# x turned in 32x32 squares by VectorE in the first graph layer, its rows loaded in pieces of 32 features

## The chip, the cores and the metric

One core of one Trainium2 chip runs the whole kernel. The time is the device time of one execution in microseconds; the span is that from the first to the last instruction of the profiled execution. Engines: PE is TensorE's matrix products (PEld its weight loads), DVE is VectorE, ACT ScalarE, POOL GpSimd, SP SyncE. SP and ACT each issue DMAs to a queue of their own: SP's is q1 in the profile, ACT's q10.

## The reference

Two graph layers with a residual and a layer norm around each, all in float32, on 10000 nodes with 128 features:

```python
def _L0_gnn_ref(user_feat, item_feat, adj, W_item, b_item, W_user, b_user):
    h = item_feat @ W_item.T + b_item
    b = user_feat @ W_user.T + b_user
    return jax.nn.relu(adj @ h + b)

def _L1_gnn_ref(h, adj, W, a):
    Wh = h @ W
    e = jax.nn.leaky_relu(Wh @ a[:128] + (Wh @ a[128:]).T, negative_slope=0.2)
    attention = jax.nn.softmax(jnp.where(adj > 0, e, NEG_INF), axis=1)
    return jax.nn.elu(attention @ Wh)

x = _layernorm(x + _L0_gnn_ref(x, item_feat, adj, W_item, b_item, W_user, b_user))
x = _layernorm(x + _L1_gnn_ref(x, adj, W, a))
```

adj is 10000 x 10000 and mostly zero. The change touches the first layer only: there x is needed with its features on the partitions, once as the moving operand of `W_user` and once as the residual.

## The kernel before, in words

**Setup.** PE turns the item features and multiplies them by W_item; the result h (79 steps of 128 nodes) stays in SBUF as the weights of the first layer's products.

**First layer.** The users (rows of adj) go in 20 blocks: 19 of IB = 512 rows and a last one of TAIL = 272, held in TW = 288 columns. `blocks` lets every engine run the same order: blocks 0, 1, 2, then a loop of two, then block NB = 19. In a block, the items go in NC = 10 chunks of 8 steps (the last has 7). adj's rows are loaded so that each partition quarter a of 32 partitions holds 32 users, with columns of its own (BASE[a]); a block has 10 load units u of 2 MB, in 5 slots of `area_r`. Of every unit SP loads quarters 0 and 1 and ACT quarters 2 and 3 (`load_adjacency`, L273 to L292), 512 KB a DMA; each load waits until DVE has turned what was in its slot. DVE turns 32x32 squares of a unit into `adj_t` (`half_transposed`, L587 to L598), two halves a chunk, double buffered by chunk: half 0 waits until PE has contracted the chunk two before, and ACT has read it. PE multiplies (`contract`, L496 to L522, products at L514): 8 steps a chunk, each two instructions, into the accumulator `acc1[par]` of 512 columns. ACT takes the sign of each chunk for a mask (L944), which DVE packs to bits (`pack1`, `pack2`, `pack3`, L662 to L682) and ACT stores.

**What goes with x.** SP's `load_x` (L312 to L322) brings the 512 rows of x of block k into `x_in` as 4 tiles of 128 rows by 128 features, in two DMAs, ahead of the adjacency units of the block (for block 0 ahead of units 2 to 4, L330). It waits for `x_turned`, which says that the block before has been read. PE transposes the four tiles into the bank `ps_x` at the head of `contract` (L498 to L503). ACT copies the bank to `x_t` (`x_copied`, L964 to L968), in its chunk 3 (in block 0 at once), after `residual_added` of the block before. PE multiplies it by W_user at the head of chunk 4 (L510 to L512), as part of the same accumulation. After the block ACT adds the bias and takes the relu (L962), DVE adds `x_t` to it in its chunk 2 of the next block (`residual`, L600 to L602), PE gets rows and scores from it (L486, L494), and DVE makes the layer norm from those (L607 to L658) in its chunks 4 to 6.

**The order of the work** is written out by hand: for DVE in `transposes` (L697 to L726), where the half transposes of chunk c stand between the packing of the chunks before; for PE in `contract`; for ACT in `layer1` (L992 to L1014); for SP in `block_loads` (L334). Each engine executes its own list in that order.

**Second layer.** 10 blocks of 1024 users; DVE makes the attention weights from the stored masks (L842), PE multiplies (L554, L555). The change does not touch it.

Of the kernel before, what the change touches and what calls it, by code (L numbers as in the profile page):

```python
# [12 lines left out]
P = 128  # L13
D = 128
Q = 32
A = P // Q
IB = 512
TPB = IB // P
# [9 lines left out]
def resnorm_two_graph_layers(nc, x, adj, item, w_item, b_item, w_user, b_user, w_att, a_att, out):  # L28
# [34 lines left out]
    with ExitStack() as ctx:  # L63
# [38 lines left out]
        x_in = area_s[:, 0, :].rearrange("p (t d) -> p t d", d=D)  # L102
# [42 lines left out]
        ps_x, ps_z, ps_tst = banks[2], banks[3:5], banks[5]  # L145
# [32 lines left out]
        x_turned_sb = sem("x_turned_sb")  # L178
# [124 lines left out]
        def _(sp):  # L303
# [8 lines left out]
            def load_x(k, width):  # L312
                if not is_first(k):
                    sp.wait_ge(x_turned, k)
                if width == IB:
                    rows = x[bass.ds(k * IB, IB), :].rearrange("(t p) d -> p t d", p=P)
                    for t in (0, TPB // 2):
                        sp.dma_start(x_in[:, t:t + TPB // 2, :], rows[:, t:t + TPB // 2, :]).then_inc(x_loaded, 16)
                else:
                    full = TAIL // P  # L320
                    sp.dma_start(x_in[:, 0:full, :], x[NB * IB:NB * IB + full * P, :].rearrange("(t p) d -> p t d", p=P)).then_inc(x_loaded, 16)
                    sp.dma_start(x_in[0:TAIL - full * P, full, :], x[NB * IB + full * P:N, :]).then_inc(x_loaded, 16)  # L322
# [123 lines left out]
        def _(pe):  # L446
# [49 lines left out]
            def contract(k, par, width, first):  # L496
                live = width if width == IB else TAIL
                pe.wait_ge(x_loaded, 32 * (k + 1))  # L498
                if not first:
                    pe.wait_ge(x_turned_sb, k)  # L500
                for t, m in (tiles_of(width) if width == IB else tiles_of(TAIL)):
                    mm = nc.tensor.transpose(ps_x[:, t * P:t * P + m], x_in[0:m, t, :], z_right[0:m, 0:m])  # L502
                mm.then_inc(x_turned, 1)  # L503
                for c in range(NC):
# [5 lines left out]
                    if c == 4:  # L510
                        pe.wait_ge(x_turned_sb, k + 1)
                        nc.tensor.matmul(acc1[par][:, 0:live], w_t[:, 1, :], x_t[:, 0:live], start=False, stop=False)  # L512
# [66 lines left out]
        def _(dve):  # L579
# [20 lines left out]
            def residual(k, width):  # L600
                dve.wait_ge(relu_done, k + 1)
                nc.vector.tensor_tensor(yz[:, 0:width], yz[:, 0:width], x_t[:, 0:width], ALU.add).then_inc(residual_added, 1)  # L602

# [93 lines left out]
            def transposes(k, par, width, first):  # L697
                for c in range(NC):
# [12 lines left out]
                    if first and c == 1:  # L711
                        dve.wait_ge(setup_products, 1)
                        nc.vector.scalar_tensor_tensor(out=z_right[:, D:TZ], in0=ps_setup[0][:, 0:2], scalar=-1.0 / D, in1=w_ts[:, :],
                                                       op0=ALU.mult, op1=ALU.add)
                        nc.vector.tensor_copy(w_fin[:, 0:D], ps_setup[1][:, 0:D])
                        nc.vector.tensor_copy(w_fin[:, D:OD], ident[:, P - 1:P]).then_inc(z_right_made, 1)
                    if not first:
                        if c == 2:
                            residual(k - 1, IB)
# [197 lines left out]
        def _(act):  # L917
# [46 lines left out]
            def x_copied(k, live):  # L964
                act.wait_ge(x_turned, k + 1)
                if not is_first(k):
                    act.wait_ge(residual_added, k)
                nc.scalar.copy(x_t[:, 0:live], ps_x[:, 0:live]).then_inc(x_turned_sb, 1)  # L968

# [22 lines left out]
            def layer1(k, par, width, first, nxt=IB):  # L992
                live = width if width == IB else TAIL
                if first:
                    x_copied(k, live)
                for c in range(NC):
# [3 lines left out]
                    if not first:  # L1000
# [4 lines left out]
                        if c == 3:  # L1005
                            x_copied(k, live)
# [160 lines left out]
```

## Time and profile before

| | before |
|---|---|
| runs | 2808.75, 2807.31, 2807.78 us (median 2807.78) |
| profiled execution | 2806.64 us, span 2804.9 us |
| mean granted PE clock | 0.993 |
| PE busy | 2757.1 us |
| DVE busy | 2427.5 us |
| ACT busy | 898.5 us |
| moved by DMA | 468.18 MB in 309589 packets |

The profiled execution is one of its own, with 1.7 us outside its span. The first layer's blocks begin on PE at 55.56 us and end before 1430 us, the second layer's products begin at 1443.92 us. How to read the lines: a timeline gives start, length, engine, line, operation, tiles, shape and count of merged instructions, and in brackets the idle time of the engine before them with what ended it. Groups give busy time and the mean of one. A matmul's end is modelled and overlaps the next one's start, so what it costs is read from the starts. A wait that was ended by "issue" was ended by nothing that the profile shows. In the list of a DMA window, the share of a queue is the time that its packets took, over 16 DMA engines; packets of one engine overlap, so shares above 100% occur.

### The profile page before, as it was taken

What the parts mean: (1) busy time and instruction counts of PE and PEld (TensorE: products, weight loads), DVE (VectorE), ACT (ScalarE), POOL (GpSimd) and SP (SyncE); (2) the same over time, 40 slices, a digit from 0 to 9 for tenths busy, and PEclk for the clock granted to TensorE, in tenths of its full rate; (3) what the DMA queues carried; (4) which work ended last, traced back from release to release, by engine and by line L of the source; (5) the groups of instructions that cost most, each with busy time, mean ns of one, the idle gap of its engine ahead of it and who ended that gap; (6) DMA issues with size and microseconds to landing.
All of it is one profiled execution on the core that took longest, in us unless ns stands there. A gap on an engine that the chain in (4) does not pass through costs nothing.

```text
span 2804.9 us, 22893 instructions
## 1 busy us (share of the span) xinstructions
PE 2757.1 (98%) x7034; PEld 1291.7 (46%) x7034; DVE 2427.5 (87%) x2634; ACT 898.5 (32%) x730; POOL 3.5 (0%) x33
## 2 busy tenths in 40 slices
PE   7999999999999999999989999999999999999997
PEld 5444444444444444444544444444444444444454
DVE  3888888888888888888889898989898989898987
ACT  2555555555555555555550010101010101010111
POOL 0000000000000000000000000000000000000000
PEclk9999999999999999999999999999999999999999
DMA  9999999999999999999890000000000001010000
GB/s 240 326 310 324 301 312 314 311 311 312 313 313 314 310 315 310 316 308 323 257 242 0 19 15 19 16 19 15 19 16 18 27 7 34 0 34 0 16 8 14
DMA packets 309589, 468.18 MB, mean 167 GB/s; under 512 B 17176, under 2 KB 144152, under 8 KB 309400
## 3 DMA queue, kind: packets, MB, share of 16 engines
q1 hardware_dynamic: 171304, 239.32, 29.7%
q10 hardware_dynamic: 138224, 228.15, 26.8%
q8 instruction: 26, 0.43, 0.1%
q14 instruction: 35, 0.29, 0.0%
HBM read 443.85 MB, written 23.55 MB: 167 GB/s over the span
## 4 chain that ended last, share of the span: by engine, by line
PE 96%; DMA 2%; DVE 1%; issue 0%; ACTq 0%; ACT 0%; SPq 0%; DVEq 0%
PE bank L514 46%; PE bank L554 24%; PE bank L555 23%; DMA area_r<-in_adj_dram 1%; PE bank L512 1%; PE bank L486 1%; PE bank L542 1%; DMA area_p<-in_L_gnn_item_feat_dram 1%; DVE adj_t L598 0%; PE bank L502 0%; PE bank L462 0%; ACTq L292 0%; DMA s_scratch<-ts_row 0%; PE bank L454 0%; DMA b_user_col<-in_L_gnn_b_user_dram 0%
## 5 line engine op out<-in xcount | busy, mean ns | idle before, releaser
L514 PE MATMUL bank<-adj_t,area_h 128*128 128x512 f32 (+1 forms) x3160 | 1338.7, 583 | 1.7 <-DVE adj_t L598 1.7
L598 DVE STREAM_TRANSPOSE adj_t<-area_r 128x2048 f32<-128x2048 f32 (+3 forms) x400 | 893.1, 2233 | 198.2 <-PE bank L514 100.8
L842 DVE SCALAR_TENSOR_TENSOR adj_t<-area_r,c_col,area_h 128x1024 f32<-128x1024 uint8 (+2 forms) x790 | 953.9, 1255 | 105.6 <-PE bank L555 104.3
L514 PEld LDWEIGHTS bank<-adj_t,area_h 128*128 128x128 f32 x3160 | 597.7, 191 | 706.1 <-issue 696.9
L944 ACT ACTIVATE mask_out<-adj_t 128x4096 uint8<-128x4096 f32 (+1 forms) x200 | 700.1, 3501 | 640.0 <-DVE packing L666 371.0
L554 PE MATMUL bank<-adj_t,area_r 128*128 128x512 f32 x1580 | 808.9, 594 | 9.0 <-DVE adj_t L842 9.0
L555 PE MATMUL bank<-adj_t,area_r 128*128 128x512 f32 (+1 forms) x1580 | 776.5, 573 | 0.0
L555 PEld LDWEIGHTS bank<-adj_t,area_r 128*128 128x128 f32 x1580 | 301.4, 191 | 377.8 <-issue 377.8
L554 PEld LDWEIGHTS bank<-adj_t,area_r 128*128 128x128 f32 x1580 | 300.3, 191 | 350.6 <-issue 323.0
L775 DVE TENSOR_TENSOR area_h<-area_p,bit_of 128x2048 uint32<-128x2048 uint32 (+1 forms) x100 | 220.8, 2208 | 0.0
L1077 ACT COPY area_h<-bank 128x512 f32<-128x512 f32 x10 | 5.8, 585 | 469.3 <-PE bank L555 469.3
L666 DVE SCALAR_TENSOR_TENSOR packing<-mask_out 128x512 uint32<-128x512 uint32 (+1 forms) x200 | 133.9, 669 | 3.1 <-ACT mask_out L944 3.0
L1095 ACT ACTIVATE area_h<-area_h,den 128x128 f32<-128x128 f32 x72 | 22.0, 388 | 168.4 <-DVE area_h L794 168.4
L672 DVE SCALAR_TENSOR_TENSOR packing<-packing 128x256 uint32<-128x256 uint32 (+1 forms) x200 | 75.4, 377 | 0.0
L1103 ACT ACT_TABLE_LOAD x9 | 11.5, 1283 | 149.9 <-DVE mv L815 149.8
L1109 ACT ACTIVATE area_s<-area_h,mean_r,rstd_o 128x128 f32<-128x128 f32 x72 | 28.7, 481 | 95.6 <-DVE mean_r L823 95.6
L681 DVE SCALAR_TENSOR_TENSOR packed<-packing 128x128 uint32<-128x128 uint32 (+1 forms) x200 | 49.3, 247 | 0.0
L1086 ACT COPY den<-bank 128x3 f32<-128x3 f32 (+1 forms) x27 | 2.6, 170 | 112.2 <-PE bank L542 112.2
L692 DVE TENSOR_TENSOR area_h<-bank,b_item_row 128x512 f32<-128x512 f32 (+1 forms) x20 | 12.6, 674 | 25.9 <-PE bank L462 25.9
L1040 ACT ACT_TABLE_LOAD x8 | 10.3, 1283 | 58.5 <-DVE area_r L751 56.4
L646 DVE TENSOR_SCALAR area_s<-bank,mv,rstd_o 128x128 f32<-128x128 f32 (+1 forms) x79 | 27.0, 403 | 0.3
L462 PE MATMUL bank<-w_t,area_p 128*128 128x128 f32 x158 | 23.5, 314 | 2.5 <-ACT area_p L934 2.5
(123 smaller groups left out, 485.2 us busy)
## 6 DMA issues: line engine op xcount, KB each, us to landing
area_r<-in_adj_dram SPq DMA_DIRECT2D x312, 512.0 KB, 10.7
area_r<-in_adj_dram ACTq DMA_DIRECT2D x312, 512.0 KB, 11.0
area_r<-in_adj_dram SPq DMA_DIRECT2D x78, 480.0 KB, 8.9
area_r<-in_adj_dram ACTq DMA_DIRECT2D x78, 480.0 KB, 8.9
mask_scratch<-packed ACTq DMA_DIRECT2D x40, 320.0 KB, 9.2
area_p<-mask_scratch SPq DMA_DIRECT2D x20, 640.0 KB, 6.1
x_scratch<-area_s ACTq DMA_DIRECT2D x20, 256.0 KB, 8.3
area_h<-x_scratch SPq DMA_DIRECT2D x10, 512.0 KB, 4.0
```

The source lines that it names most:

```text
L486: mm = nc.tensor.matmul(ps_z[t // 2][0:m, (t % 2) * TZ:(t % 2 + 1) * TZ], yz[:, t * P:t * P + m], z_right[:, :], start=True, stop=True)
L514: mm = nc.tensor.matmul(acc1[par][:, 0:live], h[:, c * SPC + s, :], adj_t[:, c % 2, s * width:s * width + live], start=(c == 0 and s == 0) ...
L554: nc.tensor.matmul(acc2[par][0][:, 0:IB], awh[:, b, :], prob[:, slot, 0:IB], start=b == 0, stop=b == STEPS - 1)
L555: nc.tensor.matmul(acc2[par][1][:, 0:width - IB], awh[:, b, :], prob[:, slot, IB:width], start=b == 0, stop=b == STEPS - 1).then_inc(step_ ...
L598: nc.vector.transpose(dst, src).then_inc(half_turned, 1)
L666: nc.vector.scalar_tensor_tensor(out=packs[:, 0:4, 0:w], in0=m[:, 0:4, :], scalar=4, in1=m[:, 4:8, :], op0=ALU.logical_shift_left, op1=ALU ...
L672: nc.vector.scalar_tensor_tensor(out=packs[:, 4:6, 0:w], in0=packs[:, 0:2, 0:w], scalar=2, in1=packs[:, 2:4, 0:w], op0=ALU.logical_shift_l ...
L681: nc.vector.scalar_tensor_tensor(out=packed[:, c // HC, at:at + w], in0=packs[:, 4, 0:w], scalar=1, in1=packs[:, 5, 0:w], op0=ALU.logical_ ...
L775: nc.vector.tensor_tensor(unpacked[:, c % 2, 0:n, 0:w], packed_in[:, par, c, None, 0:w].to_broadcast([P, n, w]), bit_of[:, 0:n, None].to_b ...
L842: nc.vector.scalar_tensor_tensor(out=prob[:, n, 0:width], in0=lhs, scalar=c_col[:, b:b + 1], in1=unpacked[:, c % 2, n, 0:width // 4].bitca ...
L944: nc.scalar.activation(mask_out[:, c % 2, 0:w], adj_t[:, c % 2, 0:w], ACT.Sign).then_inc(mask_made, 1)
L1109: last = nc.scalar.activation(o_out[0:m, t, :], quot[0:m, t * D:(t + 1) * D], ACT.Identity, bias=mean_r[0:m, t:t + 1], scale=rstd_o[0:m, t ...
```

## The change

`load_x` brings x with four DMAs, one for each group a of 32 features: partitions 32a to 32a + 31 get, for each of 16 row blocks b, 32 rows (one on each partition) of those 32 features, so each contiguous piece is 32 floats. With that, one transpose in 32x32 squares over all of `x_in` gives `x_t` with features on the partitions. DVE does it (`x_transposed`) in its chunk 2, straight into `x_t`, behind `residual` of the block before. The four PE transposes, the bank `ps_x`, ACT's copy and the semaphore `x_turned_sb` go; `x_turned` is now raised by DVE, and both PE (at chunk 4) and SP (before the next load) wait for it. For the last block 256 rows come as 8 row blocks and 16 rows by themselves, in 8 DMAs.

```diff
--- before.py
+++ after.py
@@ -99,7 +99,7 @@
         item_in = area_p[:, 0:3 * SPC * D].rearrange("p (b s d) -> p b s d", b=3, d=D)
         item_t = area_p[:, 3 * SPC * D:5 * SPC * D].rearrange("p (b w) -> p b w", b=2)
         area_s = sb("area_s", [P, 4, IB])
-        x_in = area_s[:, 0, :].rearrange("p (t d) -> p t d", d=D)
+        x_in = area_s[:, 0, :]
         x_t, yz = area_s[:, 1, :], area_s[:, 2, :]
         x1_rows = area_s[:, 3, :].rearrange("p (t d) -> p t d", d=D)
         o_out = area_s[:, 0:2, :].rearrange("p b (t d) -> p (b t) d", d=D)
@@ -142,7 +142,7 @@
 
         banks = [ctx.enter_context(nc.psum_tensor(f"bank{i}", [P, IB], F32)) for i in range(8)]
         acc1 = banks[0:2]
-        ps_x, ps_z, ps_tst = banks[2], banks[3:5], banks[5]
+        ps_z, ps_tst = banks[3:5], banks[5]
         item_banks = (banks[4:6], banks[2:4])
         h_banks = (banks[0:2], banks[6:8])
         ps_setup = banks[6:8]
@@ -175,7 +175,6 @@
         masks_stored = [sem("masks_stored0"), sem("masks_stored1")]
         x_loaded = sem("x_loaded")
         x_turned = sem("x_turned")
-        x_turned_sb = sem("x_turned_sb")
         relu_done = sem("relu_done")
         residual_added = sem("residual_added")
         z_rows_ready = sem("z_rows_ready")
@@ -312,14 +311,19 @@
             def load_x(k, width):
                 if not is_first(k):
                     sp.wait_ge(x_turned, k)
-                if width == IB:
-                    rows = x[bass.ds(k * IB, IB), :].rearrange("(t p) d -> p t d", p=P)
-                    for t in (0, TPB // 2):
-                        sp.dma_start(x_in[:, t:t + TPB // 2, :], rows[:, t:t + TPB // 2, :]).then_inc(x_loaded, 16)
-                else:
-                    full = TAIL // P
-                    sp.dma_start(x_in[:, 0:full, :], x[NB * IB:NB * IB + full * P, :].rearrange("(t p) d -> p t d", p=P)).then_inc(x_loaded, 16)
-                    sp.dma_start(x_in[0:TAIL - full * P, full, :], x[NB * IB + full * P:N, :]).then_inc(x_loaded, 16)
+
+                blocks_in = x_in.rearrange("p (b f) -> p b f", f=Q)
+                for a in range(A):
+                    cols = slice(a * Q, (a + 1) * Q)
+                    if width == IB:
+                        src = x[bass.ds(k * IB, IB), cols].rearrange("(b i) f -> i b f", i=Q)
+                        sp.dma_start(blocks_in[a * Q:(a + 1) * Q, :, :], src).then_inc(x_loaded, 16)
+                    else:
+                        full = TAIL // Q
+                        src = x[NB * IB:NB * IB + full * Q, cols].rearrange("(b i) f -> i b f", i=Q)
+                        sp.dma_start(blocks_in[a * Q:(a + 1) * Q, 0:full, :], src).then_inc(x_loaded, 16)
+                        rest = TAIL - full * Q
+                        sp.dma_start(blocks_in[a * Q:a * Q + rest, full, :], x[N - rest:N, cols]).then_inc(x_loaded, 16)
 
             for c in range(1, NC):
                 load_item(sp, c, (0, 1))
@@ -495,12 +499,6 @@
 
             def contract(k, par, width, first):
                 live = width if width == IB else TAIL
-                pe.wait_ge(x_loaded, 32 * (k + 1))
-                if not first:
-                    pe.wait_ge(x_turned_sb, k)
-                for t, m in (tiles_of(width) if width == IB else tiles_of(TAIL)):
-                    mm = nc.tensor.transpose(ps_x[:, t * P:t * P + m], x_in[0:m, t, :], z_right[0:m, 0:m])
-                mm.then_inc(x_turned, 1)
                 for c in range(NC):
                     if first and c == 0:
                         pe.wait_ge(h_cleared, 2)
@@ -508,7 +506,7 @@
                     if c == 0 and not (isinstance(k, int) and k < 2):
                         pe.wait_ge(relu_done, k - 1)
                     if c == 4:
-                        pe.wait_ge(x_turned_sb, k + 1)
+                        pe.wait_ge(x_turned, k + 1)
                         nc.tensor.matmul(acc1[par][:, 0:live], w_t[:, 1, :], x_t[:, 0:live], start=False, stop=False)
                     for s in range(steps_of(c)):
                         mm = nc.tensor.matmul(acc1[par][:, 0:live], h[:, c * SPC + s, :],
@@ -601,6 +599,12 @@
                 dve.wait_ge(relu_done, k + 1)
                 nc.vector.tensor_tensor(yz[:, 0:width], yz[:, 0:width], x_t[:, 0:width], ALU.add).then_inc(residual_added, 1)
 
+            def x_transposed(k, width):
+                dve.wait_ge(x_loaded, (4 if width == IB else 8) * 16 + 64 * k)
+                if not is_first(k):
+                    dve.wait_ge(residual_added, k)
+                nc.vector.transpose(x_t[:, 0:width], x_in[:, 0:width]).then_inc(x_turned, 1)
+
             def z_of(t):
                 return ps_z[t // 2], (t % 2) * TZ
 
@@ -714,9 +718,11 @@
                                                        op0=ALU.mult, op1=ALU.add)
                         nc.vector.tensor_copy(w_fin[:, 0:D], ps_setup[1][:, 0:D])
                         nc.vector.tensor_copy(w_fin[:, D:OD], ident[:, P - 1:P]).then_inc(z_right_made, 1)
+                    if not first and c == 2:
+                        residual(k - 1, IB)
+                    if c == 2:
+                        x_transposed(k, width)
                     if not first:
-                        if c == 2:
-                            residual(k - 1, IB)
                         if c == 4:
                             row_stats1(k - 1, IB)
                         if c == 5:
@@ -961,12 +967,6 @@
                     act.wait_ge(z_rows_ready, k)
                 nc.scalar.activation(yz[:, 0:width], acc1[par][:, 0:width], ACT.Relu, bias=b_user_col[:, 0:1]).then_inc(relu_done, 1)
 
-            def x_copied(k, live):
-                act.wait_ge(x_turned, k + 1)
-                if not is_first(k):
-                    act.wait_ge(residual_added, k)
-                nc.scalar.copy(x_t[:, 0:live], ps_x[:, 0:live]).then_inc(x_turned_sb, 1)
-
             def deviations(k, width):
                 nt = len(tiles_of(width))
                 act.wait_ge(norm1_moments, k + 1)
@@ -990,9 +990,6 @@
                 act.dma_start(s_dram[:, bass.ds(k * IB, IB)].rearrange("o (t p) -> (o t) p", p=P), ts_row[TPB:2 * TPB, :]).then_inc(s_stored_dram, 16)
 
             def layer1(k, par, width, first, nxt=IB):
-                live = width if width == IB else TAIL
-                if first:
-                    x_copied(k, live)
                 for c in range(NC):
                     if c % 2 == 1:
                         loads_ahead(k, c, nxt)
@@ -1002,8 +999,6 @@
                             relu(k - 1, 1 - par, IB)
                         if c == 1:
                             store_masks(k - 1, 1)
-                        if c == 3:
-                            x_copied(k, live)
                         if c == 4:
                             deviations(k - 1, IB)
                         if c == 6:
```

## Rows read from the trace of the kernel before

**Rows 1.** The page of the kernel before: busy time, and the chain by engine

```profile
PE 2757.1 (98%) x7034; PEld 1291.7 (46%) x7034; DVE 2427.5 (87%) x2634; ACT 898.5 (32%) x730; POOL 3.5 (0%) x33
...
PE 96%; DMA 2%; DVE 1%; issue 0%; ACTq 0%; ACT 0%; SPq 0%; DVEq 0%
```

**Rows 2.** Windows: length; busy of PE, PEld, DVE, ACT, POOL; PE clock, DMA share, GB/s

```profile
47.00:56.00 9.00, 7.28 (x65) 7.09 (x64) 6.79 (x8) 2.04 (x4) 0.00 (x0) 0.99 1.08 203
56.00:60.00 4.00, 4.00 (x8) 1.92 (x8) 3.36 (x2) 2.15 (x2) 0.00 (x0) 0.60 1.05 313
...
100.00:1385.00 1285.00, 1285.00 (x3169) 581.95 (x3168) 1094.02 (x1241) 682.73 (x257) 0.00 (x0) 1.00 1.04 311
```

**Rows 3.** Waits (us, times, longest): DVE's from 100 to 1385 us; SP's, whole span

```profile
DVE adj_t L598 <- PE bank L514: 97.1, 108, 1.9
...
SPq L292 <- DVE adj_t L598: 1131.6, 182, 16.0
```

**Rows 4.** Timeline of PE at a block boundary (start, length, line, tiles, shape, count)

```profile
758.82 0.60 PE L502 MATMUL bank<-z_right,area_s 128*128 128x128 f32 x4
759.26 16.05 PE L514 MATMUL bank<-adj_t,area_h 128*128 128x512 f32 x37
```

**Rows 5.** Timeline of DVE in the same two blocks (in brackets: idle before it)

```profile
703.09 2.31 DVE L598 STREAM_TRANSPOSE adj_t<-area_r 128x2048 f32<-128x2048 f32 x1 [0.59 <-PE bank L514]
...
710.01 2.31 DVE L598 STREAM_TRANSPOSE adj_t<-area_r 128x2048 f32<-128x2048 f32 x1 [1.31 <-issue]
...
753.01 2.31 DVE L598 STREAM_TRANSPOSE adj_t<-area_r 128x2048 f32<-128x2048 f32 x1 [1.90 <-PE bank L514]
...
755.55 2.30 DVE L598 STREAM_TRANSPOSE adj_t<-area_r 128x2048 f32<-128x2048 f32 x1
```

**Rows 6.** Groups by line and shape: busy us, mean ns of one, idle time before

```profile
L598 DVE STREAM_TRANSPOSE adj_t<-area_r 128x2048 f32<-128x2048 f32 x351 | 809.2, 2306 | 175.2 <-issue 91.5 <-PE bank L514 77.8 <-DMA area_r<-in_adj_dram 4.8
...
L598 DVE STREAM_TRANSPOSE adj_t<-area_r 128x256 f32<-128x256 f32 x9 | 3.9, 434 | 0.0
```

**Rows 7.** Timelines of the last block: DVE at chunk 2, PE at chunk 6

```profile
1394.32 2.31 DVE L598 STREAM_TRANSPOSE adj_t<-area_r 128x2048 f32<-128x2048 f32 x1 [0.79 <-issue]
...
1414.40 7.79 PE L514 MATMUL bank<-adj_t,area_h 128*128 128x272 f32 x32 [0.49 <-DVE adj_t L598]
```

**Rows 8.** SP's issue of x; packets in 1432.5:1433, 1430.5:1431, 44:45, 728:729; landing from 722.6

```profile
721.26 1.15 SPq L318 DMA_DIRECT2D area_s<-in_x_dram  x2
...
DMA packets 119, 0.02 MB, mean 33 GB/s; under 512 B 108, under 2 KB 119, under 8 KB 119
q1 hardware_dynamic: 119, 0.02, 21.8%
...
DMA packets 185, 0.09 MB, mean 189 GB/s; under 512 B 0, under 2 KB 185, under 8 KB 185
...
DMA packets 562, 0.27 MB, mean 269 GB/s; under 512 B 37, under 2 KB 562, under 8 KB 562
...
q1 hardware_dynamic: 93, 0.05, 30.1%
...
area_r<-in_adj_dram SPq DMA_DIRECT2D x2, 512.0 KB, 10.7
```

**Rows 9.** The start: timelines of PE, DVE, ACT's queue; packets in 53 to 56

```profile
55.56 0.86 PE L502 MATMUL bank<-z_right,area_s 128*128 128x128 f32 x4
56.21 15.37 PE L514 MATMUL bank<-adj_t,area_h 128*128 128x512 f32 x32
72.79 14.00 PE L514 MATMUL bank<-adj_t,area_h 128*128 128x512 f32 x32 [1.21 <-DVE adj_t L598]
...
70.42 2.31 DVE L598 STREAM_TRANSPOSE adj_t<-area_r 128x2048 f32<-128x2048 f32 x1 [2.99 <-DMA area_r<-in_adj_dram]
...
51.22 6.58 ACTq L292 DMA_DIRECT2D area_r<-in_adj_dram  x4
...
q1 hardware_dynamic: 319, 0.61, 106.3%
```

## The prediction

> **What bounds the kernel now.** The page's head first [rows 1]: PE is busy 98% of the span of 2804.9 us, and the chain that ended last is 96% PE. The reader is to see that VectorE (DVE) is busy at 87% too: no bound by its mean, but it can become one locally. The windows next [rows 2]: from 100 to 1385 us PE is busy all 1285.00 us, at full clock. The waits of that stretch say the same from the other side [rows 3]: DVE waits 97.1 us for PE at L598, PE waits for no engine but its own weight loads, which overlap products, and nobody waits for a DMA. So over the 18 block boundaries in it PE alone sets the pace, and whatever leaves PE is gained, as long as nothing else comes later than now. Two stretches differ. In the last block PE waits for DVE [rows 7]; at the start the adjacency pieces come late and PE stops for them [rows 9].
>
> **What leaves PE.** PE's timeline over a boundary [rows 4]: the transposes L502 start at 758.82, the next L514 at 759.26. Products follow each other at a fixed step, so L514 would have started at 758.82: four transposes cost 0.44 us, though the row shows 0.60 (their ends overlap the next products). Nothing hides them. Blocks 1 to 18: 18 x 0.44 = 7.9 us. Would PE run into a wait instead? The tightest place is the boundary itself: DVE ends the transposes of the new chunk 0 at 755.55 + 2.30 = 757.85 [rows 5], 0.97 us before 758.82, when PE will ask for it. But that DVE work was released by PE's progress (753.01, idle 1.90 behind L514), so it shifts along with PE and the margin stays.
>
> **ScalarE** loses one copy a block from an engine that is busy 32% and not on the chain [rows 1]: worth nothing. The bank that comes free is used by nobody.
>
> **VectorE** gains one transpose in squares of 128x512 a block. The same instruction took 2306 ns at 128x2048 and 434 ns at 128x256 [rows 6]: 1.045 ns an element more, so 434 + 256 x 1.045 = 700 ns, an estimate; 0.47 us for the last block's 288 columns. Ahead of it DVE waits for its own addition L602 to end, between 0 and 0.2 us, for which no row stands here; I take 0.1. It stands behind L602 in chunk 2, and queued behind it is L598 of chunk 3, which PE needs. There DVE sat idle 0.59 us before 703.09 and 1.31 us before 710.01 [rows 5]. So chunk 3's transposes start some 0.2 us late and chunk 4's are on time; PE has over 1 us in hand at chunk 3. Cost nothing; the cover is 1.9 us of idle time. With the cover gone, 0.7 us a block would be 12.6 us.
>
> **The last block** is the exception [rows 7]. DVE starts its chunk 2 at 1394.32, released by PE's chunk 0, and from there works without a gap until PE has waited 0.49 us for it at 1414.40. PE's chunk 0 now comes 0.47 us earlier, and DVE carries 0.47 + 0.1 us more: even. The last block gains 0 (-0.2 to +0.2).
>
> **SP's queue.** load_x(k) issues 4 DMAs for 2 (8 for 2 in the tail), at some 0.5 us each (1.15 us for 2 at 721.26 [rows 8]): +1 us a block on a queue that waits 1131.6 us for free slots [rows 3], so nothing. It now waits for DVE's x_turned instead of PE's; DVE raises that for the block before just ahead of 703.09, and SP comes to it at 721.26: no new stop. Queued behind it are the adjacency units; the first, issued at 722.7, is used at 753.01.
>
> **The transfer itself** is the unknown. 256 KB a block come as 512 packets of 512 B now and then as 2048 of 128 B: 1536 more, 96 for each of 16 DMA engines. No row shows 128 B packets in a full stream. Lower bound: 119 packets, 108 of them under 512 B, took a 21.8% share of 0.5 us: 0.218 x 16 x 500 / 119 = 14.7 ns of an engine each. Upper bound: 512 B packets of one queue, 185 in 0.5 us: 16 x 500 / 185 = 43 ns. Between: small packets from two queues, 562 in 1 us: 28.5 ns [rows 8]. I take 28.5, since the pieces are smaller than the upper row's but stream as they do: 96 x 28.5 ns = 2.7 us of DMA time more a block (1.4 to 4.2).
>
> In steady blocks this is hidden, though by a margin that must be named. While ACT's queue is full, packets of the two queues alternate: from 728 to 729 q1 moved 93 small ones. At that rate 2048 take 22 us instead of 5.5, 16.5 us more. SP's next unit, issued at 722.7, landed 10.7 us later [rows 8]; 722.7 + 10.7 + 16.5 = 749.9 is still before 753.01. Cost 0.
>
> **At the start it is not hidden.** SP issues x(0) ahead of adjacency units 2 to 4. DVE turns unit 3 at 70.42 after 2.99 us idle for the DMA, and PE stops 1.21 us before 72.79 for it [rows 9]. The late quarters are ACT's, issued from 51.22, and four issues took 6.58 us: they were held up. The queue list of 53 to 56 us has q1 (SP) with 319 packets and no line for q10 (ACT), though ACT has issued. I read this as SP's backlog going first. Then everything behind x(0) moves by 2.7 us, and with it PE's chunk 2. Bounds: 0, if ACT's queue does not depend on it, and 4.2. The 56.21 - 55.56 = 0.65 us that PE's transposes took in this block only lengthen the stop, to 1.21 + 0.65 + 2.7 = 4.6 us. A pause can lower the clock: after 47 to 56 us, where PE is busy 7.28 of 9, the granted clock in 56 to 60 is 0.60, a mix of the 1.2 and 2.4 GHz levels, worth 4 x 0.4 = 1.6 us [rows 2]. No row holds one stop of 4.6 us; I take half, 0.8 us (0 to 1.6).
>
> **The sum.** -7.9 + 2.7 + 0.8 = -4.4 us. Against the profiled execution, 2806.64 us (span 2804.9 and 1.7 around it): 2802.2. The median of the runs is 1.1 us higher, 2807.78, so 2803.4 for the median.
>
> **A rule that speaks against the change.** The Trainium skill (DMA: Bandwidth & Descriptors, Specifications) gives 512 B as the least transfer for line rate and says that below it the DMA engine does a read-modify-write. No row here shows it in a full stream; the 14.7 ns row speaks against it, weakly, as that stream was thin. By that rule the sum would be that of the second rival below.
>
> **Rivals.**
> 1. No loss at the start: ACT's quarters do not wait for SP's, or the pieces slip in between. For: nothing in the rows says that one queue's packets must wait for the other's. Against: q10's silence. Time: 2807.8 - 7.9 = 2799.9. Chance 0.28.
> 2. A piece costs double, 57 ns: 2048 x 57 / 16 = 7.3 us, against 512 x 28.5 / 16 = 0.9 now, so 6.4 us more at the start, still hidden later. -7.9 + 6.4 + 0.8 = -0.7: 2807.1. Chance 0.15.
> 3. The DMA becomes the bound; this ends on the other side. SP's queue moves 10 units of 512 packets a block; at 93 a us, the rate while both queues are full [rows 8], 55.0 us. Beside them x may take 14.7 us before the new block of 69.7 us is full: that is the point. At the same alternating rate it takes 22: 77.0 us a block, 6.9 more than the 70.1 of now, 18 x 6.9 = 124 us: 2932. Just above the point it is a few us, about 2815. For: the DMA share is 1.04 over the whole steady part [rows 2]. Against: alternation ends when ACT's four DMAs are through, and 562 small packets can go in 1 us. Chance 0.08.
> 4. DVE comes late for chunk 3 after all (a longer transpose, a long wait): 0.7 us a block on PE: -7.9 + 12.6 + 3.5 = +8.2: 2816.0. Against: 1.9 us of idle time. Chance 0.04.
> 5. The transposes' removal gains nothing, as PE then waits for chunk 0 of the next block. Only the start's 3.5 us remain: 2811.3. Against: the 0.97 us. Chance 0.03.
>
> **The numbers.** A measurement of this kernel can tell about 0.2%, 5.6 us, from no change. The forecast has the last 0.42 and a range of its own from 2801.3 (1.4 at the start, clock kept) to 2805.7 (4.2 and 1.6). Faster by over 5.6 us (below 2802.2): rival 1 nearly whole, 0.27, and 0.13 of the forecast (cheap pieces): 0.40. Slower by over 5.6 us (above 2813.4): rivals 3 and 4 and a start worse than any bound, 0.14. Within: 0.46. The range goes from 2799.2 (rival 1 less the runs' spread) over the forecast and rival 2 up to rival 5, 2811.5; rivals 3 and 4 are left out.
>
> **What would show it.** PE: no L502, products of a chunk recurring after 69.67 us instead of 70.11, no idle time from 100 to 1385 us. DVE: 20 more transposes of about 700 ns, less idle before chunk 3. Start: units 2 and 3 landing 2 to 4 us later and PE's stop before chunk 2 at 4 to 5 us, perhaps with a lower clock behind it; if the stop is under 2 us, rival 1 holds. Packets under 512 B up by some 40,000. It would be wrong if DVE waited for DMA in steady blocks (rival 3), PE for L598 at chunk 3 (rival 4), or chunks still recurred after 70.1 us without transposes (rival 5).

## The result, and the profile after

| | before | after |
|---|---|---|
| median of 12 runs each | 2808.12 us | 2801.51 us (2798.41 to 2806.8) |
| ratio after/before, with its 95% interval | | 0.9975 [0.9968, 0.9982] |
| profiled execution | 2806.64 us, span 2804.9 | 2799.53 us, span 2797.5 |

The kernel became faster by 6.6 us by the medians, by 5.1 to 9.0 us by the interval (0.0018 and 0.0032 of 2808.12). The sum had said -4.4, the forecast 2803.4. The medians lie on the side of "faster by over 5.6 us" (chance 0.40), but the interval reaches across that bound into "within" (0.46), so the result does not part the two. From profile to profile the span is 7.4 us shorter, and that difference can be read piece by piece. In the experiments below, one run of e1_pieces_only (2935.28 us, granted clock 0.942) and one of b1_act_early (3250.13 us, 0.847) fell into a slower state and are left out.

The page of the kernel after, beside [rows 1]: busy time, the chain by engine, and the packets.

```profile
PE 2746.7 (98%) x6955; PEld 1280.3 (46%) x6955; DVE 2439.3 (87%) x2654; ACT 889.2 (32%) x710; POOL 3.5 (0%) x33
...
PE 96%; DMA 2%; DVE 1%; ACTq 0%; issue 0%; ACT 0%; SPq 0%; DVEq 0%
...
DMA packets 340292, 468.18 MB, mean 167 GB/s; under 512 B 57880, under 2 KB 174856, under 8 KB 340104
```

PE has 79 instructions fewer, DVE 20 more, ACT 20 fewer; the chain has kept its shares. 340292 - 309589 = 30703 packets more are the 20 blocks of x with about 1536 more each. Under 512 B there are 57880 for 17176 before, 40704 more, as forecast ("some 40,000").

**The steady part.** The window of the kernel after that answers to the last of [rows 2]:

```profile
100.00:1378.00 1278.00, 1278.00 (x3099) 573.96 (x3099) 1105.63 (x1261) 674.86 (x239) 0.00 (x0) 1.00 1.04 313
```

DVE's waits from 100 to 1378 us, for [rows 3]:

```profile
DVE adj_t L596 <- PE bank L512: 86.2, 90, 1.9
DVE adj_t L596 <- issue: 78.2, 68, 2.0
```

Two pieces of its chain of waits (start, length, what), one block apart:

```profile
255.19 33.48 PE bank L512 x78
...
324.86 33.48 PE bank L512 x78
```

PE (products now at L512) is busy all the 1278 us, at full clock, and a block recurs after 324.86 - 255.19 = 69.67 us. DVE still waits for PE, 10.9 us less than before in all. Nobody waits for a DMA.

DVE's timeline of chunks 2 and 3 of a block, where [rows 5] stood for before:

```profile
699.38 0.71 DVE L606 STREAM_TRANSPOSE area_s<-area_s 128x512 f32<-128x512 f32 x1
700.02 2.27 DVE L596 STREAM_TRANSPOSE adj_t<-area_r 128x2048 f32<-128x2048 f32 x1
...
702.51 2.31 DVE L596 STREAM_TRANSPOSE adj_t<-area_r 128x2048 f32<-128x2048 f32 x1
...
706.79 2.31 DVE L596 STREAM_TRANSPOSE adj_t<-area_r 128x2048 f32<-128x2048 f32 x1 [1.20 <-issue]
```

The new transpose took 711 ns (estimate 700). The idle 0.59 us before chunk 3 is gone, and before chunk 4 it is 1.20 us instead of 1.31: two chunks later DVE has nearly caught up.

**The last block** ([rows 7]). PE stops before chunk 6, in its timeline:

```profile
1407.02 7.79 PE L512 MATMUL bank<-adj_t,area_h 128*128 128x272 f32 x32 [0.86 <-DVE adj_t L596]
```

0.86 us instead of 0.49: of the 0.47 us that PE gained at this boundary, 0.37 go back.

**The start** ([rows 9]). PE's timeline of the kernel after:

```profile
55.52 13.90 PE L512 MATMUL bank<-adj_t,area_h 128*128 128x512 f32 x32
72.05 15.48 PE L512 MATMUL bank<-adj_t,area_h 128*128 128x512 f32 x32 [2.63 <-DVE adj_t L596]
87.36 1.02 PE L510 MATMUL bank<-area_s,w_t 128*128 128x512 f32 x2
```

SP's timeline, the issues of x(0) and x(1):

```profile
39.57 5.29 SPq L320 DMA_DIRECT2D area_s<-in_x_dram  x4
...
90.79 10.21 SPq L320 DMA_DIRECT2D area_s<-in_x_dram  x4
```

Its windows, columns as in [rows 2]; the clock stands third from the end:

```profile
56.00:60.00 4.00, 4.00 (x11) 1.85 (x10) 3.32 (x2) 2.91 (x1) 0.00 (x0) 1.00 1.04 312
...
71.00:76.00 5.00, 3.96 (x6) 1.90 (x7) 4.75 (x6) 4.89 (x2) 0.00 (x0) 0.66 1.07 340
```

The multiplication by W_user comes at 87.36 instead of 86.63. So the account of the span, by the starts of instructions, is: start +0.7, nineteen boundaries -8.5 (PE runs from 88.22 to 1393.65, 1305.43 us, for 1313.92 before), last block +0.4 (from there to PE's last rows of the layer, which start at 1422.85 for 1430.22). The sum is -7.4, which is the whole of it: what comes behind takes 1374.65 us in this profile and 1374.68 in that of before.

### The profile page after: what moved, and what is told of

It reads as the page before. It is cut to its first block, busy times and chain, and to the rows that moved or that the text cites. A ratio compares the mean times of both kernels' runs of the same rounds, so it can differ in the third digit from the quotient of the medians.

```text
span 2797.5 us, 22810 instructions
## 1 busy us (share of the span) xinstructions
PE 2746.7 (98%) x6955; PEld 1280.3 (46%) x6955; DVE 2439.3 (87%) x2654; ACT 889.2 (32%) x710; POOL 3.5 (0%) x33
## 2 busy tenths in 40 slices
DMA packets 340292, 468.18 MB, mean 167 GB/s; under 512 B 57880, under 2 KB 174856, under 8 KB 340104
## 4 chain that ended last, share of the span: by engine, by line
PE 96%; DMA 2%; DVE 1%; ACTq 0%; issue 0%; ACT 0%; SPq 0%; DVEq 0%
PE bank L512 46%; PE bank L552 24%; PE bank L553 23%; DMA area_r<-in_adj_dram 1%; PE bank L510 1%; PE bank L490 1%; PE bank L540 1%; DMA area_p<-in_L_gnn_item_feat_dram 1%; DVE adj_t L596 0%; ACTq L291 0%; PE bank L466 0%; DMA area_r<-s_scratch 0%; PE bank L458 0%; DMA b_user_col<-in_L_gnn_b_user_dram 0%; DMA s_scratch<-ts_row 0%
## 5 line engine op out<-in xcount | busy, mean ns | idle before, releaser
L512 PE MATMUL bank<-adj_t,area_h 128*128 128x512 f32 (+1 forms) x3160 | 1335.4, 583 | 3.5 <-DVE adj_t L596 3.5
L512 PEld LDWEIGHTS bank<-adj_t,area_h 128*128 128x128 f32 x3160 | 597.8, 190 | 718.3 <-issue 707.3
```

The lines of the kernel that those rows point to most:

```text
L512: mm = nc.tensor.matmul(acc1[par][:, 0:live], h[:, c * SPC + s, :], adj_t[:, c % 2, s * width:s * width + live], start=(c == 0 and s == 0) ...
```

## The experiments

| run | what it is | median us (runs) | ratio to before [95%] |
|---|---|---|---|
| after_again | the changed kernel, again | 2800.3 (5) | 0.9967 [0.9955, 0.998] |
| e1_pieces_only | before, x in pieces | 2807.43 (11) | 0.9993 [0.9984, 1.0002] |
| e2_whole_rows | after, x in whole rows | 2803.21 (11) | 0.9975 [0.9967, 0.9984] |
| e3_pe_back | after, four PE transposes a block put back | 2809.68 (11) | 1.0003 [0.9994, 1.0011] |
| c1_x_behind | after, x behind two adjacency units | 2799.06 (7) | 0.997 [0.9959, 0.9981] |
| e4_x0_late | after, x(0) behind units 2 to 4 | 2812.74 (11) | 1.0013 [1.0004, 1.0022] |
| b1_act_early | after, ACT's first late units earlier | 2798.41 (5) | 0.9964 [0.9952, 0.9977] |
| b3_all | c1, e4 and b1 together | 2807.75 (11) | 0.9997 [0.9988, 1.0006] |
| b4_best | c1 and b1 together | 2796.34 (5) | 0.9955 [0.9941, 0.9969] |
| e5_rows_late | e4 with whole rows | 2806.13 (1) | |
| p2_pieces | after, pieces of 16 features | 2818.71 (1) | |
| d5_dve | after, x turned five times | 2813.89 (1) | |

The medians of before beside them were 2809.57 (29 runs) for the first four, 2808.69 (25) for the next four, 2808.0 (9) for the last four. The last three kernels ran once each, so they have no interval, and what is said of them is read from their traces.

### The parts of the change: again, pieces alone, whole rows, PE's work back

The changed kernel with no edit:

> The changed kernel once more, as the measure for the three kernels beside it. Theory A (all of the gain is PE's: 18 boundaries x 0.44 us = 7.9, the small pieces cost nothing on the path, the start differs by the clock alone): about 7 us below the kernel before, block period on PE 69.67 us. Rival B (the pieces cost some 3.5 us at the start, as the prediction had it, and something else gives it back): the same time, so this run alone does not tell them apart.

The kernel before, with the `load_x` of the kernel after, and PE's transposes left as they are:

```diff
-        for t in (0, TPB // 2):
-            sp.dma_start(x_in[:, t:t + TPB // 2, :], rows[:, t:t + TPB // 2, :]).then_inc(x_loaded, 16)
+        for a in range(A):
+            src = x[bass.ds(k * IB, IB), cols].rearrange("(b i) f -> i b f", i=Q)
+            sp.dma_start(blocks_in[a * Q:(a + 1) * Q, :, :], src).then_inc(x_loaded, 16)
```

> The kernel before with one thing of the change: x comes in pieces of 32 features per partition quarter (4 DMAs of 128 B pieces); PE still transposes and ACT still copies. What is transposed is then x in another arrangement, so the output is not the reference's. Theory A: within 1 us of the kernel before, block period 70.11 us, PE's stop before its third chunk within 1 us of 1.2. Rival B: 3 to 4 us slower than before, with a stop of about 4 us there.

The kernel after, with the `load_x` of the kernel before:

> The changed kernel with x loaded in whole rows of 512 B, as before the change; DVE still turns it in squares, so the arrangement of x is not the reference's. Theory A: within 1 us of the changed kernel. Rival B: 3 to 4 us faster than the changed kernel, near 2798.

The kernel after, with four transposes of the identity into the free bank at the head of `contract`:

```diff
+                for t, m in (tiles_of(width) if width == IB else tiles_of(TAIL)):
+                    nc.tensor.transpose(banks[2][:, t * P:t * P + m], ident[0:m, :], ident[0:m, 0:m])
```

> The changed kernel with four PE transposes put back at the head of each block (of the identity, into a bank nobody reads), waiting for nothing. Theory A: 18 x 0.44 + 0.5 = 8.4 us slower than the changed kernel, about 1 us above the kernel before; block period 70.11 us. If the gain came from the waits and copies that went with the transposes, it stays: the time of the changed kernel.

**Measured.** With PE's transposes back the gain is gone, 1.0003; with whole rows it is there, 0.9975; with the pieces alone nothing is to be told from no change, 0.9993; the 3 to 4 us that the rival expected of them lie outside its interval, which ends at 1.0002. In the traces the same: e3_pe_back recurs after 70.11 us and needs 1313.91 us from 89.71 to 1403.62, e2_whole_rows needs 1305.43. So 8.5 us are the price of PE's transposes and nothing else's, and the gain is theirs. The last block's stop tells DVE's part: 0.49 us in e1_pieces_only, as before, 0.86 to 0.87 in the three kernels beside it, in which DVE turns x.

**The start.** Had the pieces made everything behind x(0) later, unit 3 would be turned late where x comes in pieces. DVE turned it at 69.68 (after), 70.17 (after_again), 69.01 (e1), 71.00 (e3) with pieces, and at 70.42 (before) and 70.94 (e2) with whole rows: the pieces made nothing late. What unit 3 does follow is ScalarE's (ACT's) own issue. ACT's timeline of the kernel after, where [rows 9] has 51.22 and 6.58 for before:

```profile
51.19 5.85 ACTq L291 DMA_DIRECT2D area_r<-in_adj_dram  x4
```

| | x | ACT's four issues: start, held | unit 3 turned | from that start |
|---|---|---|---|---|
| before | whole rows | 51.22, 6.58 | 70.42 | 19.20 |
| e2_whole_rows | whole rows | 51.82, 6.71 | 70.94 | 19.12 |
| after | pieces | 51.19, 5.85 | 69.68 | 18.49 |
| after_again | pieces | 51.49, 5.88 | 70.17 | 18.68 |
| e1_pieces_only | pieces | 50.76, 5.79 | 69.01 | 18.25 |
| e3_pe_back | pieces | 52.60, 5.82 | 71.00 | 18.40 |

In pieces ACT is held 0.7 to 0.9 us less, and unit 3 comes 0.4 to 1.0 us sooner behind ACT's issue; the forecast had the opposite sign. These are single executions. SP issues its first units behind x 4 us later in pieces (44.90 for 40.65), which may leave ACT's packets more room, but no run here varies that alone.

Besides this, how early PE finished chunks 0 and 1, and where a stretch at the lower clock fell, differ. PE's timeline of e1_pieces_only:

```profile
55.53 13.90 PE L519 MATMUL bank<-adj_t,area_h 128*128 128x512 f32 x32
71.38 14.00 PE L519 MATMUL bank<-adj_t,area_h 128*128 128x512 f32 x32 [1.95 <-DVE adj_t L603]
```

And of e2_whole_rows:

```profile
55.93 13.90 PE L509 MATMUL bank<-adj_t,area_h 128*128 128x512 f32 x32
73.31 15.70 PE L509 MATMUL bank<-adj_t,area_h 128*128 128x512 f32 x32 [3.48 <-DVE adj_t L593]
```

32 products take 13.9 us at full clock. In before [rows 9] and in after_again the slower 15.4 to 15.6 us came ahead of the stop, which absorbed them: PE would have waited anyway. In after, e2 and e3 they came behind it and cost about 1.5 us; in e1 and c1_x_behind the clock did not fall. What decides between the three isn't settled here.

**A wait that nobody had forecast** shows in after_again and e1_pieces_only. DVE's timeline of after_again:

```profile
121.83 2.31 DVE L596 STREAM_TRANSPOSE adj_t<-area_r 128x2048 f32<-128x2048 f32 x1 [1.84 <-DMA area_r<-in_adj_dram]
...
126.55 2.31 DVE L596 STREAM_TRANSPOSE adj_t<-area_r 128x2048 f32<-128x2048 f32 x1 [2.10 <-DMA area_r<-in_adj_dram]
```

Its PE:

```profile
128.92 20.87 PE L512 MATMUL bank<-adj_t,area_h 128*128 128x512 f32 x48 [1.18 <-DVE adj_t L596]
```

Its SP:

```profile
89.78 11.09 SPq L320 DMA_DIRECT2D area_s<-in_x_dram  x4
```

The four DMAs of x(1) hold SP's queue for 11.09 us, at a point where both queues carry units (in before x(1) held it 0.98 us), and the adjacency units behind them are issued that much later; in block 1 PE runs into the hole, 1.18 us (1.37 in e1). After and e3 were late from the start and met no hole; e2 and before, with whole rows, have none.

### Is it SP's queue? x behind two units

```diff
-                    if u == 0:
-                        load_x(k, width)
                     load_adjacency(...)
+                    if u == 1:
+                        load_x(k, width)
```

> The changed kernel with x of blocks 1 to 19 loaded behind the block's first two adjacency units on SP's queue, not ahead of them; block 0 as it is. Theory C (new: the pieces hold SP's queue some 10 us at x(1), so that block 1's first units come late and PE stops 1.2 to 1.4 us at about 129 us, unless it is late itself): that stop is gone, no wait of DVE for a DMA behind 100 us, time 0 to 1.4 us below the changed kernel. Rival (the stop is one of DMA bandwidth and not of the queue's order): the stop stays.

PE's timeline from the second half of block 0 on:

```profile
86.94 61.10 PE L512 MATMUL bank<-adj_t,area_h 128*128 128x512 f32 x142
```

No stop in block 1: the hole is gone, though the issue still takes 9.71 us (at 104.08). The median, 2799.06, is 1.2 us below that of after_again; the two ratios, 0.997 and 0.9967, can't tell them apart. Nor does this run alone prove the order on SP: b1_act_early, below, has x in front and SP held for 12.82 us, and no stop either. Together with p2_pieces, where the queue is held twice as long and the stop grows ninefold, the held queue is the best account of the hole, but it is argued from single traces and not shown; how often it decides, runs of this number can't say.

### x(0) behind units 2 to 4, in pieces and in whole rows

```diff
-            load_x(0, IB)
             for u in range(2, RAW):
                 load_adjacency(...)
+                if u == RAW - 1:
+                    load_x(0, IB)
```

> The changed kernel with x(0) behind adjacency units 2 to 4 on SP's queue. My forecast's step (everything behind x(0) moves by its DMA time) would give the start 2 to 3 us back: unit 3 turned at 67 to 68 us in place of 69.7 to 71.0. Theory A (ACT's quarters do not wait for x(0)): unit 3 is turned at 69 to 71 us as before, the time within 1 us of the changed kernel.

> x(0) behind units 2 to 4, as in the run that got 4 us slower, but in whole rows of 512 B (x in another arrangement, so the output is not the reference's). If the number of packets makes x land late, because packets of the two queues alternate one by one: 512 in place of 2048 take a quarter of the 20 us, DVE waits for x under 3 us or not at all, and the time is near the changed kernel's. If the place in the queue alone does it: DVE waits some 10 us for x again and the time is near 2812.

e4_x0_late became slower than before, 2812.74 us, with an interval wholly above 1. SP's timeline:

```profile
44.20 21.43 SPq L320 DMA_DIRECT2D area_s<-in_x_dram  x4
```

DVE's:

```profile
86.36 0.71 DVE L607 STREAM_TRANSPOSE area_s<-area_s 128x512 f32<-128x512 f32 x1 [10.22 <-DMA area_s<-in_x_dram]
```

PE's:

```profile
91.85 9.55 PE L513 MATMUL bank<-adj_t,area_h 128*128 128x512 f32 x16 [7.60 <-DVE adj_t L597]
```

And the packets from 66 to 86 us, with the two queues' own (packets, MB, share):

```profile
DMA packets 3835, 4.69 MB, mean 235 GB/s; under 512 B 1636, under 2 KB 1636, under 8 KB 3835
...
q10 hardware_dynamic: 1914, 3.69, 85.0%
q1 hardware_dynamic: 1921, 1.00, 23.9%
```

Here the third rival's mechanism is seen at work: while both queues are full, their packets alternate one to one (1914 and 1921), at 96 a us for each. SP's small packets then go no faster than ACT's of 2 KB; 2048 of them need 2048 / 96 = 21.3 us, DVE waits 10.22 us for x, and PE 7.60 for DVE. SP's issue is held for 21.43 us, but ahead of that transfer, from 44.20 to 65.63: from 47 to 59 us the whole core moved 98 packets under 512 B and SP's queue 1298 packets of about 1.9 KB, the units in front. So the hold is largely a wait for what stands ahead in the queue, and that it equals the 21.3 us is no more than chance. In whole rows (e5_rows_late) DVE doesn't wait for x at all, so it is the number of packets that makes x late. But that kernel's 2806.13 was not "near the changed kernel's": its items came later too (first product at 59.26), PE stopped 2.94 us, and 32 products took 16.99 us. So part of e4's loss seems to be the new order's and not the pieces', as far as one run tells.

### ACT's late units earlier, and the versions together

```diff
             for c in range(1, NC):
                 load_item(act, c, (2, 3))
+                for u, late in ((2, 7), (3, 8)):
+                    if c == late:
+                        load_adjacency(act, 0, u, IB, (2, 3))
-            for u in range(2, RAW):
+            for u in range(4, RAW):
```

> The changed kernel with ACT issuing its quarters of units 2 and 3 three and two item chunks earlier, behind its copies of item chunks 7 and 8. If unit 3 is late because ACT issues it late: unit 3 is turned 4 to 6 us earlier, PE's stop of 1.1 to 2.6 us before its third chunk and the clock loss behind it go, 2 to 4 us below the changed kernel. Rival (the 16 DMA engines are what is full at the start): the item rows come later instead, the first product starts later, and the time is the same or worse.

> All three edits together: x behind two units, x(0) behind units 2 to 4, ACT's units 2 and 3 early. If the two stops are what is left of the start: 3 to 5 us below the changed kernel, near 2797, and over 0.3% below the kernel before. Rival: one stop is only traded for another, and it ends within 1 us of the changed kernel.

> The changed kernel with ACT's units 2 and 3 issued early and x of blocks 1 to 19 behind two units, x(0) left where it is, ahead of units 2 to 4. Theory C (two stops are left of the start, before PE's third chunk and in block 1; x(0) must stay ahead of the large packets): neither stop, 2 to 3 us below the changed kernel, near 2798. Rival (the early units only delay the item rows by as much): equal to the changed kernel within 1 us.

PE of b4_best:

```profile
58.61 27.63 PE L512 MATMUL bank<-adj_t,area_h 128*128 128x512 f32 x64
86.08 1.02 PE L510 MATMUL bank<-area_s,w_t 128*128 128x512 f32 x2
86.93 61.10 PE L512 MATMUL bank<-adj_t,area_h 128*128 128x512 f32 x142
```

With ACT's quarters of units 2 and 3 issued among the items, the first product comes 3 us later, but the 64 behind it run without a stop and without the slow stretch: 86.08 at W_user for 87.36 in after. With x behind two units on top there is no stop in block 1. But c1_x_behind is at W_user at 86.08 too, in a start whose clock did not fall, so these two profiles show no gain of the early units; by the times, b1_act_early, 0.9964 [0.9952, 0.9977], can't be told from after_again either. Unit 3 was turned at 67.78 in b1_act_early and 68.86 in b4_best, 1 to 2 us earlier than in after for the 4 to 6 expected. b3_all has x(0) late as well, and with it e4's wait (10.41 us), so it falls back to 2807.75. **b4_best**, 2796.34 us and 0.9955 [0.9941, 0.9969], has the lowest ratio, 11.7 us below before. Its interval overlaps those of the changed kernel, of c1_x_behind and of b1_act_early, so that it is faster than those is likely and not shown.

### Sizes: pieces of half the width, and five transposes on DVE

```diff
-                        sp.dma_start(blocks_in[a * Q:(a + 1) * Q, :, :], src).then_inc(x_loaded, 16)
+                        for p in range(2):
+                            src = x[bass.ds(k * IB, IB), a * Q + p * w:a * Q + (p + 1) * w].rearrange("(b i) f -> i b f", i=Q)
+                            sp.dma_start(blocks_in[a * Q:(a + 1) * Q, :, p * w:(p + 1) * w], src).then_inc(x_loaded, 16)
```

> The changed kernel with x in pieces of 16 features (64 B): 8 DMAs and 4096 packets a block, the same bytes. By the steady margin of the trace (SP's queue is held 6 us by 2048 pieces, the first unit behind them has 30 us to its use): SP's queue held 12 to 13 us a block, more stops at the start (2 to 5 us), the steady period still 69.67 us; 2802 to 2806. If the DMA becomes the bound at this count (rival 3 of the prediction): a period of over 70 us, DVE waiting for DMA in steady blocks, over 2815.

SP's queue in p2_pieces at x(1) and in a steady block:

```profile
89.55 23.95 SPq L322 DMA_DIRECT2D area_s<-in_x_dram  x8
...
737.46 13.25 SPq L322 DMA_DIRECT2D area_s<-in_x_dram  x8
```

Its waits from 86 to 1400 us:

```profile
DVE adj_t L598 <- DMA area_r<-in_adj_dram: 20.6, 4, 10.8
PE bank L514 <- DVE adj_t L598: 15.1, 2, 10.9
```

Twice the pieces hold SP twice as long, and the hole in block 1 grows from 1.18 to 10.9 us, with a second one behind it: 2818.71. Without these 15.1 us it would have been at 2803.6, inside the expected 2802 to 2806; the expectation had only 2 to 5 us of stops. Steady blocks still recur after 69.67 us: there even 13 us of a held queue cost nothing.

```diff
+                for n in range(4):
+                    nc.vector.transpose(x_t[:, 0:width], x_in[:, 0:width]).then_inc(x_again, 1)
+                    dve.wait_ge(x_again, 4 * k + n + 1)
                 nc.vector.transpose(x_t[:, 0:width], x_in[:, 0:width]).then_inc(x_turned, 1)
```

> The changed kernel with DVE turning x five times a block, each after the end of the one before: 4 x 0.8 = 3.2 us more on DVE in chunk 2 (0.5 us each in the last block). The trace of the changed kernel shows no idle time before chunk 3 and 1.20 us before chunk 4, and about 2 us between the end of chunk 3's transposes and PE's use of them. So chunk 3 comes about 1 us late for PE, 18 or 19 times: 18 to 22 us slower, near 2820, plus 2 us in the last block. If the cover is larger than I read it: within 2 us of the changed kernel.

PE's waits in d5_dve from 150 to 1378 us:

```profile
PE bank L513 <- DVE adj_t L597: 4.7, 18, 0.3
```

Its PE at chunk 3 of a block and at the same place of the next:

```profile
712.35 1.06 PE L491 MATMUL bank<-z_right,area_s 128*128 128x130 f32 x8
713.66 7.13 PE L513 MATMUL bank<-adj_t,area_h 128*128 128x512 f32 x16 [0.26 <-DVE adj_t L597]
...
782.55 1.05 PE L491 MATMUL bank<-z_right,area_s 128*128 128x130 f32 x8
```

Four transposes more delay chunk 3 by 3.0 us on DVE (143.59 to 146.58 in block 1), but a block recurs after 782.55 - 712.35 = 70.20 us, only 0.53 us later. So behind the change DVE had some 2.5 us left before PE felt it, more than I had expected. Of the 14.4 us between this span (2811.9) and the changed kernel's, 18 x 0.53 = 9.5 are that, 1.6 the start (the products behind W_user begin at 89.80 for 88.22) and 2.1 the last block, with stops of 1.24 and 1.15 us; the other 1.2 us come behind the last block, in what the edit doesn't touch.

## Why the prediction was right, and where its sum was not

- **What leaves PE.** Right. 0.44 us a boundary, 70.11 to 69.67 us; e3_pe_back takes exactly that back. The sum counted 18 boundaries, -7.9; the nineteenth, into the last block, belongs to the last block below.
- **ScalarE**: nothing, as said: it stays at 32%.
- **VectorE.** Right: 711 ns for 700, 478 for 470 in the last block, no loss at chunk 3. The fourth rival is out, and d5_dve shows by how much: it would take some 2.5 us more of DVE work a block, by its one run.
- **The last block.** "Even" was nearly so: +0.47 gained, 0.37 given back, net -0.1, within the range of 0.2.
- **SP's queue.** The term was mis-sized: "+1 us a block" is 5.7 to 6.4 us in steady blocks and 10.21 at x(1), for 1.0 to 1.15 us before. I took the issue to cost by the DMA; it goes by the pieces in it, and by what stands ahead of them in the queue. In steady blocks the cost of nothing held nonetheless (SP still waits 963.3 us for free slots, for 1131.6 before). At x(1) it did not always: 1.18 and 1.37 us in after_again and e1, none in after. The margin of the steady blocks was wider than forecast: the packets alternate from 724 to 728 us (492 of SP's, 467 of ACT's), then SP's queue moves 1836 in the next 4 us. The unit behind x, issued at 724.73, landed 8.9 us later, at 733.6, against 749.9 in the forecast and 733.4 before.
- **The transfer.** A small packet costs less than I took. From 44 to 47 us of the kernel after:

```profile
DMA packets 2815, 0.66 MB, mean 220 GB/s; under 512 B 1992, under 2 KB 2815, under 8 KB 2815
...
q1 hardware_dynamic: 2276, 0.41, 78.1%
```

  0.781 x 16 x 3000 / 2276 = 16.5 ns of an engine each, near the lower bound of 14.7, not at 28.5. The Trainium skill (DMA: Bandwidth & Descriptors, Specifications) expects a read-modify-write below 512 B; at 16.5 ns a packet of mostly 128 B this trace doesn't show it, and the second rival with its 57 ns is out.
- **The start: the step that failed.** "Everything behind x(0) moves by 2.7 us" and the 0.8 for the clock were 3.5 us together; measured are 0.74. Units didn't come later: unit 3 was turned at 69.68, 0.74 us earlier than before. So the first term is -0.74 us for +2.7, and the clock's is +1.5 for 0.8. I had read q10's silence as a backlog with x in it going first. From 50 to 53 us of the kernel after:

```profile
DMA packets 327, 0.63 MB, mean 210 GB/s; under 512 B 19, under 2 KB 19, under 8 KB 327
```

  In before it is 20 packets under 512 B. x's last DMA was issued before 44.9 and landed 5.6 us later, by 50.5. So x was through when the silence behind ACT's issue began, and SP's packets in the silence (0.61 MB in 319, [rows 9]) are units. The silence is the same with and without pieces: q10's first packets come in the half microsecond that begins 5.9 to 6.2 us behind ACT's first issue of these units (49.98 in before, 49.94 in after), in before, after, after_again, e1, e2 and e3. Only in p2_pieces, whose SP issues its units from 49.26 us on, that is 3.6 us; so the units ahead seem to count and not x, but no run shows what sets the time. PE's stop of 2.63 us is longer than the 1.21 of before because PE arrived early, without its transposes and at full clock from 56 to 60 us; behind the stop the clock was 0.66 from 71 to 76 us, which made its 32 products 1.5 us longer (72.05 to 87.36 for 13.8 at full clock). 1.5 less the 0.74 that they began earlier is the 0.7 us paid. So the first rival was nearer than the forecast for this stretch, though my sign for it ("under 2 us") was badly chosen: a stop's length doesn't say who was late.
- **Third rival.** Its mechanism is real (e4_x0_late, one to one at 96 a us), its point isn't reached: in steady blocks the unit behind x lands as before, and SP still waits for slots.

In sum: -7.9 for PE held; at the start 3.5 us were charged and 0.7 paid. By that alone it would have been -7.2, and the span changed by -7.4. The median, 2801.51, is inside the range that the forecast gave itself (from 2801.3) only because that range began at a start of 1.4 us. That the loss there was small is the first rival's case (2799.9), and the 0.7 us that were paid came from where the slow clock fell in this execution, which is luck: after_again reached W_user at 86.38, 0.25 us before the kernel before.

## What to carry to other kernels

Work that leaves a full engine is gained one to one, and the neighbour that takes it pays nothing while its idle time stands behind the point of use. When a load is cut into small pieces, count their cost on the issuing queue before the bytes: what stands behind them on that queue is late, and here that showed at the start, where both queues were full of units, not in the steady part. To say that a transfer made something late, compare when it arrived, not how long its user stood still.

## What the hardware did that I had not expected

- **Issuing small pieces holds the queue.** Four DMAs of 512 pieces each took 4.7 to 5.5 us at x(0), 5.6 to 6.4 in steady blocks, 10.0 to 12.8 at x(1) ahead of its units, and 21.43 behind three units; eight of 512 took 8.2, 13 and 24 us. The Trainium skill (Perfetto Trace Analysis, What "DMA-bound" means) reads such a stretch on the issuing engine as descriptor generation; the same 2048 pieces at 5.29 and at 21.43 us say that here a wait for the packets ahead in the queue is in it too.
- **Small packets go at the other queue's pace.** With both queues full, x's 128 B packets alternate with ACT's 2 KB ones, so the whole core moves only 207 GB/s (71 to 76 us of e4_x0_late), for 366 in before's 60 to 71 us. The bytes are missing on SP's side and not on ACT's: ACT's queue moves 505 packets, 0.97 MB, in those 5 us, 101 a us, and 1036 packets, 2.02 MB, in the 11 us of before, 94 a us.
- **ACT's queue stayed silent for 6 us** behind its first issue of units at the start, while SP's moved 2 KB packets, in six traces alike (3.6 us in p2_pieces).
- **The clock's slow stretch moved** by some 15 us between runs of one and the same kernel, and with it 1.5 us between the path and its cover.
